# A graph network kernel: bucket counts in quarters on four partition groups, and nine rows of the second layer loaded during the last hop

**Trace summary.** The page is one execution under the profiler, slowest core; times in us unless marked ns, Lnnn a source line. Parts: engine busy times, 40 slices in busy tenths (PEclk is TensorE's granted clock), DMA queues, the critical chain, the costliest instruction groups (busy, mean ns, idle before and its releaser), DMA issues. The chain is left out here.

```text
span 2978.7 us, 85138 instructions
## 1 busy us (share of the span) xinstructions
PE 2433.1 (82%) x31930; PEld 2178.5 (73%) x31931; DVE 2071.0 (70%) x5236; ACT 837.5 (28%) x2424; POOL 608.2 (20%) x1022
## 2 busy tenths in 40 slices
PE   2011388888799999976799999899998999987997
PEld 2011387888799999962599999899997999982443
DVE  6899899999644444431588888688887889883002
ACT  0000288888200000000333334334333343330000
POOL 0077777773000000000011111111112001000000
PEclk7555599999999999988799999899999999998998
DMA  1245366666200000038333335233332333328665
GB/s 50 74 151 164 117 215 231 227 226 228 74 2 2 2 2 2 2 149 359 132 132 113 120 130 196 87 123 130 130 109 100 132 130 130 130 78 364 283 259 211
DMA packets 119302, 409.16 MB, mean 137 GB/s; under 512 B 33004, under 2 KB 58408, under 8 KB 96808
## 3 DMA queue, kind: packets, MB, share of 16 engines
q1 hardware_dynamic: 48978, 312.82, 28.0%
q10 hardware_dynamic: 56806, 92.10, 8.6%
q0 software_dynamic: 13312, 1.30, 0.6%
HBM read 312.37 MB, written 93.79 MB: 136 GB/s over the span
## 5 line engine op out<-in xcount | busy, mean ns | idle before, releaser
L2906 PE MATMUL e_z_ps<-e_weighted_hot,e_edge 128*128 128x128 f32 x3900 | 555.3, 284 | 29.4 <-PE e_edge_ps L2892 15.7
L3109 DVE TENSOR_SCALAR e_weighted_hot<-iota_free,att_dst_loc,e_attention 128x128 f32<-128x128 f32 x1950 | 563.7, 350 | 0.5
L2886 PE MATMUL e_edge_ps<-e_node_parts,e_hot_in 128*128 128x128 bf16 (+1 forms) x5850 | 542.5, 221 | 10.3 <-POOLq L3075 10.3
L2906 PEld LDWEIGHTS e_z_ps<-e_weighted_hot,e_edge 128*128 128x128 f32 x3900 | 480.8, 193 | 40.9 <-issue 23.9
L2889 PE MATMUL e_edge_ps<-e_node_parts,e_hot_in 128*128 (+1 forms) x5850 | 492.4, 194 | 0.0
L2055 POOL DMA_INDIRECT bucket_slots<-sent_rec,sent_index x416 | 426.5, 1025 | 271.6 <-DVE sent_index L2108 145.1
L2886 PEld LDWEIGHTS e_edge_ps<-e_node_parts,e_hot_in 128*128 128x128 bf16 x5850 | 396.1, 99 | 20.6 <-POOLq L3075 11.7
L2981 ACT COPY e_edge<-e_edge_ps 128x256 f32<-128x256 f32 (+1 forms) x525 | 187.3, 357 | 720.0 <-DVE e_scored L3096 643.1
L2889 PEld LDWEIGHTS e_edge_ps<-e_node_parts,e_hot_in 128*128 128x128 bf16 x5850 | 359.0, 98 | 0.1
L2354 PE MATMUL chip_hop_ps<-fast_parts_even,counts_on_chip 128*128 128x192 bf16 x3125 | 262.6, 248 | 24.7 <-DVE fast_parts_even L2372 13.2
L2354 PEld LDWEIGHTS chip_hop_ps<-fast_parts_even,counts_on_chip 128*128 128x128 bf16 x3125 | 260.2, 98 | 27.1 <-issue 23.7
(11 more groups left out here) (329 smaller groups left out, 3241.5 us busy)
## 6 DMA issues: line engine op xcount, KB each, us to landing
e_hot_in<-hot_rows SPq DMA_DIRECT2D x75, 1664.0 KB, 6.6
last_rows<-weight_rows SPq DMA_DIRECT2D x32, 1600.0 KB, 16.2
by_weight_rows<-weight_rows SPq DMA_DIRECT2D x25, 1600.0 KB, 22.0
hot_rows<-build_hot_out ACTq DMA_DIRECT2D x150, 256.0 KB
weight_rows<-build_w_out ACTq DMA_DIRECT2D x150, 256.0 KB
last_early_rows<-weight_rows SPq DMA_DIRECT2D x21, 1600.0 KB, 17.8
send_keys<-key_rows SPq DMA_DIRECT2D x16, 1664.0 KB
e_attr_in<-attr_cols SPq DMA_DIRECT2D x75, 224.0 KB, 6.9
```

What stands on the lines that cost most here:

```text
L2886: nc.tensor.matmul(place[:, D:3 * D], hot_at(r, 0, j), of(j if j < B else b, k, slice(D, 3 * D)), start=(t % 2 == 0 and k == 0), stop=Fals ...
L2906: mm = nc.tensor.matmul(z_ps[:, r, 0:P], edge[:, q, t, :], weighted[:, q, t, :], start=(q == 0 and t == 0), stop=(4 * q + t == J - 1))
L3109: ins = nc.vector.tensor_scalar(weighted[:, q, t, :], g.iota_free[:, :], w.dst_loc[:, bass.ds(tile, 1)], att[:, q, t:t + 1], ALU.is_equal, ...
```

**Starting point.**

- median of three executions: 2977.84 us
- the profiled execution, its own time: 2981.99 us
- its span: 2978.7 us
- mean granted TensorE clock: 0.906 of full
- PE busy: 2433.1 us (82%)
- DVE busy: 2071.0 us (70%)
- ACT busy: 837.5 us (28%)
- POOL busy: 608.2 us (20%)

**Task.**

```python
edge_index = jnp.stack([src, dst])
x = _layernorm(x + _L0_gnn_ref(x, src, dst), axis=-1)                          # 10 hops: segment_sum(h[src], dst), scaled
x = _layernorm(x + _L1_gnn_ref(x, edge_index, edge_weight, eps), axis=-1)      # (1+eps)*x + segment_sum(w * x[dst], src), w = 0 where src == dst
x = _layernorm(x + _L2_gnn_ref(x, edge_index, edge_attr_3, ...), axis=-1)      # 3 attention layers over the edges
x = _layernorm(x + _L3_gnn_ref(x, edge_index, edge_weight, theta_f, theta_b), axis=-1)  # 3 weighted propagations
```

**Change tried.**

`count_edges` now treats the 416 tiles as four quarters of 104. Quarter k is counted on partitions 32k to 32k+24, so that one scan instruction covers the same column of all four quarters, and sums of whole quarters, made by two matmuls, are put in as the starting value of each quarter. The one-hots are made in two halves, the copies out of PSUM are ScalarE's. In the sending, the turned one-hots of four sets are made by one instruction on four partition groups. The counts' memory is laid out so that its first 18 block rows lie under the ring's nine row buffers: each buffer is loaded once the last hop has used two of the block rows. The normalization ahead of the second layer runs in five pieces, and the small loads are spread among its roots and come before the tenth row.

```diff
 
-    B, T = S.blocks, S.in_tiles
+    B, T, NG = S.blocks, S.in_tiles, S.groups
+    R = 32
+    QT = T // NG
     CH = S.rank_half
-    NB = T // CH
+    NC = QT // CH
+    per_bank = 512 // B
+    halves = [(0, 3 * per_bank), (3 * per_bank, QT)]
+    banks = [(k, k * per_bank, min((k + 1) * per_bank, QT)) for k in range(-(-QT // per_bank))]
+    group = lambda k: slice(k * R, (k + 1) * R)
...
+        @block.scalar
+        def _(act):
...
+            nc.scalar.activation(ones[:, :], g.iota_free[:, 0:QT + 1], ACT.Copy, bias=1.0, scale=0.0).then_inc(masks, 1)
+            for n, (k, lo, hi) in enumerate(banks):
+                act.wait_ge(counted, n + 1)
+                nc.scalar.copy(tile_counts[:, 1 + lo:1 + hi, :].rearrange("p t a -> p (t a)"),
+                               count_ps[:, k, 0:(hi - lo) * B]).then_inc(copied, 1)
+
         @block.tensor
         def _(pe):
-            pe.wait_ge(hot, 2)
...
+            pe.wait_ge(zeroed, 1)
+            for k, _, _ in banks:
+                nc.tensor.matmul(count_ps[:, k, :], nothing[:, 0:P], nothing[:, :], start=True, stop=True)
+            for n, (k, lo, hi) in enumerate(banks):
+                pe.wait_ge(hot, 2 if hi <= halves[0][1] else 4)
+                for t in range(lo, hi):
+                    for i in range(NG):
+                        c = i * QT + t
+                        mm = nc.tensor.matmul(count_ps[i * R:i * R + B, k, (t - lo) * B:(t - lo + 1) * B], dst_hot[:, c, :],
+                                              g.src_hot[:, c, :], start=True, stop=True, skip_group_check=True)
...
-            io = g.iota_free[:, 0:B].unsqueeze(1).broadcast_to([P, T, B])
-            for hots, blk in ((g.src_hot, g.src_blk), (dst_hot, g.dst_blk)):
-                nc.vector.tensor_tensor(hots[:, :, :], blk[:, :].unsqueeze(2).broadcast_to([P, T, B]), io,
-                                        ALU.is_equal).then_inc(hot, 1)
...
-                nc.vector.tensor_copy(tile_counts[:, n * CH:(n + 1) * CH, :].rearrange("b t a -> b (t a)"),
-                                      count_ps[:, n % 2, 0:CH * B]).then_inc(copied, 1)
...
+            for lo, hi in halves:
+                io = g.iota_free[:, 0:B].unsqueeze(1).unsqueeze(1).broadcast_to([P, NG, hi - lo, B])
+                for hots, blk in ((g.src_hot, g.src_blk), (dst_hot, g.dst_blk)):
+                    of = blk[:, :].rearrange("p (k t) -> p k t", k=NG)[:, :, lo:hi]
+                    nc.vector.tensor_tensor(hots[:, :, :].rearrange("p (k t) a -> p k t a", k=NG)[:, :, lo:hi, :],
+                                            of.unsqueeze(3).broadcast_to([P, NG, hi - lo, B]), io, ALU.is_equal).then_inc(hot, 1)
+            dve.wait_ge(copied, len(banks))
+            nc.vector.tensor_reduce(of_group[:, :], tile_counts[:, 1:QT + 1, :].rearrange("p t a -> p a t"), AX.X,
+                                    ALU.add).then_inc(grouped, 1)
+            dve.wait_ge(spread_out, 1)
+            nc.vector.tensor_copy(tile_counts[:, 0, :], sum_ps[:, 0:B]).then_inc(summed, 1)
+            nc.vector.tensor_copy(total[:, :], sum_ps[:, B:2 * B]).then_inc(load_ready, 1)
+            dve.wait_ge(summed, 1)
             for a in range(B):
-                nc.vector.tensor_tensor_scan(g.counted[:, 1:T + 1, a], ones[:, :], tile_counts[:, :, a], 0.0,
...
+                nc.vector.tensor_tensor_scan(g.counted[:, :, a], ones[:, :], tile_counts[:, :, a], 0.0,
                                              ALU.mult, ALU.add).then_inc(scanned, 1)
...
-        self.blks = sb("blks", [B, 2, C2 * P])
-        self.hot_t = sb("hot_turned", [B, 2, C2 * P], BF16)
+        self.blks = sb("blks", [P, C2 * P])
+        self.hot_t = sb("hot_turned", [P, 4, C2 * P], BF16)
...
+class Counts:
...
+    def __init__(self, nc, S, rows_memory, counts_memory):
+        self.S = S
+        width = S.blocks * P
+        self.rows = rows_memory.enter_context(nc.sbuf_tensor("first_rows", [P, self.ROWS, width], F32))
+        self.rows_in = [rows_memory.enter_context(semaphore(nc, f"first_row_landed_{r}")) for r in range(self.ROWS)]
+        self.lower = self.rows.bitcast(BF16)
+        self.upper = counts_memory.enter_context(nc.sbuf_tensor("counts_on_chip", [P, S.blocks - 2 * self.ROWS, width], BF16))
...
             for q in range(NCH):
-                if q >= 2:
-                    sp.wait_ge(hot_ready, q - 1)
-                    sp.wait_ge(same_ready, q - 1)
+                if q < SETS:
+                    since(sp, hot_ready, q)
+                    for i in range(S.groups):
+                        rows = slice((i * SETS + q) * C2, (i * SETS + q + 1) * C2)
+                        sp.dma_start(s.blks[i * 32:(i + 1) * 32, :],
+                                     g.blk_rows[rows, :].rearrange("t e -> (t e)").unsqueeze(0).broadcast_to([32, C2 * P])).then_inc(blks_in, 16)
+                since(sp, same_ready, q - 1)
                 rows = slice(q * C2, (q + 1) * C2)
-                sp.dma_start(s.blks[:, q % 2, :], g.blk_rows[rows, :].rearrange("t e -> (t e)").unsqueeze(0).broadcast_to([B, C2 * P])).then_inc(keys_in[q % 2], 16)
                 sp.dma_start(s.keys[:, q % 2, :], g.key_rows[rows, :].rearrange("t e -> (t e)").unsqueeze(0).broadcast_to([P, C2 * P])).then_inc(keys_in[q % 2], 16)
 
             full = (B - 1) * P
...
                 cols = slice(q * C2, (q + 1) * C2)
-                dve.wait_ge(keys_in[h], q // 2 * 32 + 32)
-                if q >= 2:
-                    dve.wait_ge(looked, q - 1)
-                nc.vector.tensor_scalar(s.hot_t[:, h, :], s.blks[:, h, :], g.iota_part[0:B, 0:1], None, ALU.is_equal).then_inc(hot_ready, 1)
+                if q < SETS:
+                    dve.wait_ge(blks_in, (q + 1) * S.groups * 16)
+                    nc.vector.tensor_scalar(s.hot_t[:, q, :], s.blks[:, :], g.local[:, 0:1], None, ALU.is_equal).then_inc(hot_ready, 1)
...
+                nc.scalar.copy(counts.at(b, q * 512, q * 512 + n), count_ps[:, u % 2, 0:n]).then_inc(count_taken, 1)
                 act.wait_ge(summed, u + 1)
...
 
+        @block.sync
+        def _(sp):
+            for r in range(Counts.ROWS):
+                sp.wait_ge(summed, (S.hops - 1) * B + 2 * r + 2)
+                sp.dma_start(counts.rows[:, r, :], g.weight_rows[r]).then_inc(counts.rows_in[r], 16)
...
         sem = lambda n: ctx.enter_context(semaphore(nc, f"{name}_{n}"))
-        rows = ctx.enter_context(nc.sbuf_tensor(f"{name}_rows", [P, ring, B * P], F32))
+        rows = g.chip_counts.rows if first else ctx.enter_context(nc.sbuf_tensor(f"{name}_rows", [P, ring, B * P], F32))
...
+        landed = g.chip_counts.rows_in if first else [sem(f"row_landed_{s}") for s in range(ring)]
         used = sem("row_used")
         cleared = sem("diagonal_cleared")
...
                     sp.wait_ge(used, after + 1)
-                sp.dma_start(rows[:, s, :], g.weight_rows[b]).then_inc(landed[s], 16)
+                if not first or n >= ring:
+                    sp.dma_start(rows[:, s, :], g.weight_rows[b]).then_inc(landed[s], 16)
 
         @block.tensor
...
-                first.turn_weights(pe, acc[:, 7, :])
-                pe.wait_ge(first.x_ready, 1)
             pe.wait_ge(made, 1)
             for p in range(NP):
                 own = steps[p * B:(p + 1) * B]
                 order = chunk_orders[p]
                 for i in range(0, B, 2):
-                    if first and i == 4:
+                    if first and i == 2:
+                        first.turn_weights(pe, acc[:, 7, :])
+                    if first and i == 8:
                         first.multiply_weights(pe, acc[:, 7, :])
                     pair = own[i:i + 2]
+                    if first:
+                        pe.wait_ge(first.x_ready, max(step[2] for step in pair) // S.ring + 1)
                     for k, (_, _, b, s, turn) in enumerate(pair):
                         pe.wait_ge(landed[s], turn * 16)
                         if clear_diagonal:
...
             nc.vector.tensor_copy(fold[D:P, :], g.ident[D:P, D:P]).then_inc(made, 1)
+            def clear(step):
+                _, _, b, s, turn = step
+                dve.wait_ge(landed[s], turn * 16)
+                own_block = rows[:, s, b * P:(b + 1) * P]
+                nc.vector.tensor_tensor(own_block, own_block, g.off_diagonal[:, :], ALU.mult).then_inc(cleared, 1)
+
             if first:
+                NG = B // S.ring
+                for q in range(NG + 1):
+                    first.norm(dve, q)
+                    for i in range((q - 1) * 4, q * 4) if 1 <= q <= 2 else ():
+                        clear(steps[i])
                 first.vector(dve, acc[:, 7, :])
             for p in range(NP):
                 if clear_diagonal:
-                    for i, (_, _, b, s, turn) in enumerate(steps[p * B:(p + 1) * B]):
+                    for i in range(8 if first else 0, B):
                         if first and i == 10:
                             first.more_vector(dve, acc[:, 7, :])
```

(119 more changed lines are left out.)

110 lines of the change are left out of this document (59 added, 51 removed).

**Outcome.** New time over old: 0.9718, so faster.

The kernel after takes 2893.65 us (median of four executions, 2888.23 to 2901.28) against 2977.38 us before (four executions, 2976.61 to 2981.77). The ratio is 0.9718, with a 95% interval of 0.9694 to 0.9742: 84 us less (77 to 91). The two profiled executions differ by 87.8 us. The profiled execution took 2893.68 us, its span is 2890.9 us, the mean granted clock 0.917; PE is busy 2420.0 us (before 2433.1), DVE 2009.9 (2071.0), ACT 846.5 (837.5), POOL 591.8 (608.2).

What follows compares the result with a forecast made beforehand. VectorE's chain was taken to bound counting, sending and building, and loads the layer by weights; savings of 55 and 32 us sum to 87 us, giving 2891 us, with 8 in 10 between 2872 and 2920.

Steps and rivals of the forecast that it cites:

- 55 and 32: Savings claimed: 55 us in counting and sending, 32 us in the layer by weights; together 87 us.
- two stages, each bound by another thing: Counting and sending, where VectorE is the chain, and the layer by weights, bound by its loads.
- Counting: From the last one-hots to the end of the counting stage: 69 us become some 30, 38 us saved.
- its own terms (13, 7, 3, 2 and 4 us): Counting after the change: scans 13 us, behind the last one-hots 7, reduction 3, group sums 2, tail 4.
- Sending: Sending loop: 12 of 16 one-hot steps of 1.94 us go, 23 us, less 2 us for a longer first load.
- GpSimd: GpSimd's sending starts only some 36 us earlier and ends at 669 us, before the last records' load at 672.
- it just fits: GpSimd's new end, 669 us, against the last block's records loaded at 672; so 55 us was taken.
- Building: Building of matrices: bound by VectorE, reached near 288 us instead of 347; a shift of 58, taken as 55 us.
- The second layer: Layer by weights, bound by loads: small loads end near 1329, last row lands near 1396; 35 us go, taken as 32.
- the second term: In the layer by weights, behind the small loads: 16 rows take 62 us and the records 5 us.
- TensorE isn't the bound of the layer: Layer by weights: VectorE's pieces of the norm let TensorE begin near 1318, so it is not the bound.
- The slower end: Transfers slow last hop's matmuls, clock stays at half through the layer, GpSimd holds back building: 2990 us; slower 0.02.

Runs made afterwards that it cites:

- counting and sending part alone: Kernel before with only the counting in quarters and the one-hots of four sets at once: 2925.19 us, ratio 0.9814.
- rows part alone: Kernel before with only the counts under the row buffers, nine loads under the last hop, norm in pieces, small loads spread: 2948.74 us, ratio 0.9901.

**Why the prediction was right in its sum, and which terms were off.**

The main cause of the measured outcome: VectorE's chain ahead of the building became 60.4 us shorter, which went through to the end of the building whole, and nine of the 25 row loads that bound the second layer moved under the last hop, which, with the norm in pieces and the small loads put ahead, made that layer 28.4 us shorter (23.8 us of it by the moved loads). With the counting and sending part alone the kernel took 2925 us (55 less than before), with the rows part alone 2949 us (29.5 less), and both together 2894 us (84 less). The forecast had 55 and 32, together 87 us. By the medians 84 were saved, between the two profiled executions 87.8.

- **Where the gain lies.** The forecast put the whole gain in two stretches, each bound by another thing, and let the two add. That is what the runs with each part alone show: 55 + 29.5 = 85 against 84 us (77 to 91).
- **Counting.** The forecast turned 69 us into some 30 and booked 38 us saved; its own terms (13, 7, 3, 2 and 4 us) add up to 29, which would be 40. Measured were 24.2 us, so 45 us are saved. Right were the scans (12.0 us, forecast 13) and that they are the largest term. Mis-sized was what stays behind the last one-hots: the forecast had 7 us of matmuls and copies, the trace has 2.40. At the old pace, 0.91 us for 26, the last 176 matmuls would take 6 us; written to four groups of partitions they take 1.64 us. The other way, the reduction, forecast as 3 us, took 4.80.
- **Sending.** The forecast had 23 us for twelve one-hot steps less, and 2 us given back in the first load; net 21. Measured are 15: the distance of two sets fell from 12.92 to 11.08 us, which is 22 us for twelve, but the first set ends 3.1 us later and sets two to four lose 3.7 us more. The failed step is that the blocks' loads were taken to cost only in the first set. Each of the first four sets loads blocks for 128 partitions instead of 25, and the DMA share in the first 29 us rises from 0.60 to 0.87. These loads ran at 209 GB/s with the DMA engines fully busy, where those of the keys reached 426, and with one buffer for the blocks each has to wait for the one-hots of the set before. With the keys asked for ahead of the blocks the building began at the same 286.8 us, so another order in SyncE's queue doesn't win the loss back. Whether a second buffer would stays open.
- **GpSimd.** The forecast had GpSimd end at 669 us, 3 us ahead of the last load of records: "it just fits" (by its own shift of 36 us the end would be 667). The last issue is at 643.4 us, 26 us ahead. The mechanism, that it never holds back the building, was right: no wait for records is in the trace, and with the counting and sending part alone the kernel saved 55 us (49 to 62), more than the 42 us by which GpSimd started earlier. Mis-sized was its duration, taken as unchanged at 552 us; it is 535. In the kernel before, 15 of its indirect DMAs took 2.2 to 2.7 us instead of 0.97, as many as there were one-hot steps of VectorE beside the sending; with three such steps left beside it, three are long (2.75, 2.50 and 1.62 us). That is 18 us of GpSimd's busy time in these issues (426.5 before, 408.7 after). By the Trainium skill, page "SBUF — State Buffer", section "Who interferes with whom", an instruction of the tensor_scalar kind can take the port pair that VectorE shares with GpSimd and then blocks GpSimd until it ends. The trace agrees: an issue begun at 176.91 us, 0.37 us into such a step of 1.94 us, took 2.41 us. This touches no term of the time, since GpSimd had slack.
- **Building.** The forecast let 58 us pass through it unchanged to arrive as 55. The building took 420.7 us after 420.6, so nothing was lost; the 3 us taken off for a tight fit weren't needed.
- **The second layer.** The forecast had it bound by transfers, with small loads until 18 us into the layer, then 67 us for sixteen rows and the records: last row after 85 us. The small loads' issues ended after 19.8 us, and from the first row's issue to the last row's clearing 72.4 us passed, together 92.2. Mis-sized by 5 us was the second term, of which the forecast had set aside 3 us (35 less 3 is its 32). It counted bandwidth only. Sixteen rows and the records are 28.2 MB, and at the measured 426 GB/s that is an estimate of 66 us; most of the other 6 us lie before the first bytes and behind the last. The tenth row was cleared 12.4 us after its issue; in the kernel before, where the records had landed by then, it was 6.5 us. The last row came 28.3 us earlier in the layer than before, and the layer was 28.4 us shorter, not 32. With the nine loads put back to the start of the layer it took 132.3 us: 23.8 of the 28.4 us are theirs, and 4.6 us, for which the forecast had no term, go with the norm in pieces and the small loads' new order, which no run separates.
- **TensorE isn't the bound of the layer.** Forecast to begin 7 us into the layer, it began 8.0 us in, and over the last twelve rows each clearing that it depends on still waited 3.5 us or more for its transfer. Its early start is not without use, though: the tenth row needs the buffer of the first, which TensorE gave up 15.4 us into the layer, 4 us before that row was asked for. Before the change TensorE began only 18.8 us in. What the layer would take without the norm in pieces no run shows.
- **The slower end** did not come about. Transfers under the last hop were to slow its matmuls: 124 matmuls ran in 10 us of that hop at 2 GB/s and 124 at 428 GB/s. The kernel with the rows part alone, which had the transfers, had the shortest hops of all, 539.7 us, and the kernel with the counting and sending part alone, without them, the longest, 550.5. The granted clock was to stay at half through the layer: its mean there was 0.89, after 0.80 before. And GpSimd held nothing back.

The misses have both signs (counting +7, sending -6, building +3, layer -4, hops -5, the rest +4), and they cancel. That is luck: the total came out at 2893.65 us for a forecast of 2891, closer than its parts. The hops' 5 us go with the granted clock (0.98 instead of 0.99 over all ten), and the 4 us of the rest are within what six kernels with the same attention showed (1527.7 to 1531.4 us); no run shows either to be owed to the change.

**What to carry to other kernels.**

When a chain of small instructions runs on a few partitions, count how many groups of partitions stand idle beside it: 25 scans over 416 columns on 25 partitions became 25 scans over 105 columns on 128, and the fix-up between the groups cost two tiny matmuls and a reduction of 4.8 us. The price of such spreading is in the inputs: what was loaded for 25 partitions is now loaded for 128, so look at the DMA share of that stretch, and at the rate that such a load reaches (here 209 GB/s for the blocks and 426 for the keys), before booking the whole gain.

A layer bound by its loads gains what can be moved ahead of it, and buffers need not be free as a whole for that: memory that dies piece by piece in the last pass of the stage before can take the next stage's rows as it dies. Check that the stage before has spare bandwidth (the hops moved 2 GB/s) and expect less than the transfers' own time (nine rows of 3.84 us are 34.6 us, and 23.8 were won): what stood beside them, here 20 us of small loads and the first use of the first buffer, becomes the new start.

**What the runs showed of the hardware.**

Matmuls with a 25-column stationary operand and 25 moving columns went 3.5 to 3.8 times as fast when four in turn wrote to four different groups of 32 partitions. TensorE's rows of the counting, in the kernel before and in the kernel after, at a granted clock of 0.50 in both:

```profile
75.78 0.91 PE L1862 MATMUL early_count_ps<-src_hot,early_dst_hot 128*25 128x25 bf16 x26 [0.17 <-DVE early_tile_counts L1879]
```

```profile
49.58 1.70 PE L1896 MATMUL early_count_ps<-src_hot,early_dst_hot 128*25 128x25 bf16 x183 [9.97 <-DVE early_dst_hot L1919]
...
58.89 1.64 PE L1896 MATMUL early_count_ps<-src_hot,early_dst_hot 128*25 128x25 bf16 x176 [4.30 <-DVE early_dst_hot L1919]
```

That is 35 ns for one before (0.91 / 26) and 9.3 ns after (1.64 / 176), 3.8 times the pace. With the last matmul's own duration taken off each batch (183 and 188 ns on average) it is 29 and 8.3 ns, 3.5 times. The Trainium skill, page "TensorEngine Tiling (Array Packing)", section "Key Properties", states that different tiles of the array can run their weight loads and matmuls in parallel; the trace agrees, with 3.5 to 3.8 times the pace on four column groups.

An indirect DMA issue of GpSimd took 2.2 to 2.7 us instead of 0.97 when a one-hot step of VectorE had begun just before it (15 of 15 in the kernel before). VectorE's step and GpSimd's issue in the kernel before:

```profile
176.54 1.94 DVE L2084 TENSOR_SCALAR send_hot_turned<-send_blks,iota_part 25x3328 bf16<-25x3328 f32 x1
```

```profile
176.91 2.41 POOL L2055 DMA_INDIRECT bucket_slots<-sent_rec,sent_index  x1 [0.30 <-issue]
```

Small loads in SyncE's queue wait behind large ones. The 56 small loads (2.2 KB each) were issued in 18.8 us when the nine rows had landed before, and in 43.9 us when the nine rows were asked for just ahead of them.

A granted clock of 0.98 instead of 1.00 over the second half of the hops went with 5 to 11 us more in hops whose matmuls are the same in all six kernels (539.7 to 550.5 us). That is larger than several terms of this study, and the reason to compare stretch by stretch before a difference of 0.2% in the total is given a cause.
